# Latent attention with scores computed once, and a transpose by VectorE and DMA in place of the second scores

### Which function is being tuned?

```python
def _L0_attn_ref(x_bld, Wq, Wkv_down, Wk_up, Wv_up, Wout):
    q_blhd = jnp.einsum('bld,dhk->blhk', x_bld, Wq)
    latent_bll = jnp.einsum('bld,dc->blc', x_bld, Wkv_down)
    k_blhd = jnp.einsum('blc,chk->blhk', latent_bll, Wk_up)
    v_blhd = jnp.einsum('blc,chk->blhk', latent_bll, Wv_up)
    attn = jnp.einsum('bqhd,bkhd->bhqk', q_blhd, k_blhd) / jnp.sqrt(HD)
    attn = softmax(where(key <= query, attn, neg_inf), axis=-1)
    y_blhd = jnp.einsum('bhqk,bkhd->bqhd', attn, v_blhd)
    return jnp.einsum('bqhd,hdo->bqo', y_blhd, Wout)

xn = _layernorm(x)
s = _L0_attn_ref(xn, ...)
g = _silu(_L0_ffn_ref(xn, ...))
return x + s * g
```

### Which lines change?

Only the attention stage changes. Scores are computed once, as [query, key], with the causal mask added by four small matmuls. ScalarE exponentiates them with the row maximum as bias and sums each row in the same instruction; VectorE takes the reciprocal; GpSimd scales the probabilities. To have keys on the partitions, VectorE transposes 32x32 blocks and SyncE issues sixteen transfers per unit that carry blocks between partition groups. There are 96 units now: with query tiles 0 to 3, 8 heads each, with tiles 4 to 7, 4 heads each; pairs of heads within them are numbered k. Chunks of tokens are 256 instead of 512. The plan is made by a small simulation with a cost for each event; of its functions only lines are shown here. Removed lines are left out of the diff: they are the parts `scores`, `shifts`, `step`, `weigh`, `totals`, `exps`, `guess`, `divide`, `largest`, `rows`, `normalise` and `add` of the kernel before.

```diff
 NC = N // CH
 SB = 4
 QN = SB * NC
+QS = 5
+TZ = 2
+NZ = NT // TZ
+Z = B * NZ
 TC = CH // P
 DH = 64
 LH = 8
...
+    LONG = NT // 2
+    COST = (1.604, 2.082, 2.254, 2.792, 3.198, 3.737, 4.276, 3.949)
+    RANK = {
+        "pe": {"latent": -43.48, "values": -12.13, "query": -12.95, "scores": -4.48, "weigh": 0.22, "wout": 30.6,
+              "back": 42.59},
+        "act": {"split_x": -19.3, "latent": -29.32, "values": -25.55, "query": -26.21, "exp": 0.83,
+              "evacuate": 25.55, "gate": 0.13},
+        "dve": {"latent": -30.34, "query": -62.48, "largest": -5.28, "share": 7.33, "blocks": 6.74, "gate": 1.49,
+              "back": 48.62},
+        "pool": {"split_x": -20.09, "scale": -2.99, "divide": 29.98},
+        "sp": {"xn": -40, "f": 11, "x": 27.5, "move": 8.69, "store": 37.94},
     }
...
+        self.units = [(b, t, r) for b in range(B) for c in range(NZ) for r in range(4 if c * TZ >= self.LONG else 2)
+                      for t in range(c * TZ, (c + 1) * TZ)]
...
+    def count(self, u):
+        return 2 if self.units[u][1] >= self.LONG else 4
...
+        if kind == "move":
+            return 0.6 * 16
...
+    def arrange(self):
+
+
+        self.program = {engine: [] for engine in self.queues}
+        self.bank, self.before = {}, {}
...
+        mx = sb("g_mx", [P, 2, 4, 2])
+        sm = sb("g_sm", [P, 2, 4, 2])
+        rl = sb("g_rl", [P, 2, 4, 2])
+        even = sb("g_pp", [P, WIDE])
+        BT = sb("g_bt", [P, 2, 4, WIDE // 4])
+        PT = sb("g_turned", [P, 2, 4, WIDE // 4])
...
+                def move(u):
+
+                    sp.wait_ge(s["blocks"], 2 * first[u + 1])
+                    if u >= 2:
+                        sp.wait_ge(s["pv"], u - 1)
+                    for i in range(4):
+                        for j in range(4):
+                            sp.dma_start(PT[32 * j:32 * j + 32, u % 2, i, 0:run(u)], BT[32 * i:32 * i + 32, u % 2, j, 0:run(u)]
+                                         ).then_inc(s[f"pt{u % 2}"], 16)
+
...
+                def scores(k, banks):
+
+                    u, p = pairs[k]
+                    b, t, r = units[u]
+                    z, tok = tile(u)
+                    jp, n = r * plan.count(u) + p, keys(u)
+                    at = GP // 2 * z + jp // 2
+                    if k == 0:
+                        pe.wait_ge(s["cut"], 4)
+                    pe.wait_ge(s["qlo"], at + 1)
+                    pe.wait_ge(s["latlo"], z + 1)
+                    blocks = [(c, min(n - c, CH)) for c in range(0, n, CH)]
+                    for c, w in blocks:
+                        o = lambda a: scored(k, a)[:, c:c + w]
+                        for i, (q_, l_) in enumerate(((qh, lath), (qh, latl), (ql, lath))):
+                            for a in range(2):
+                                rows = slice(64 * a, 64 * a + 64)
+                                last = pe.matmul(o(a), q_[rows, at % QS, jp % 2, tok], l_[rows, b % 2, c:c + w], start=(i == 0),
+                                                 stop=(i == 2 and c + w < n), skip_group_check=True)
                     for i in range(2):
                         for a in range(2):
                             rows = slice(64 * a, 64 * a + 64)
+                            last = pe.matmul(scored(k, a)[:, n - P:n], eye[rows, i, :], cut[rows, i, :], start=False,
+                                             stop=(i == 1), skip_group_check=True)
                     last.then_inc(s["sc"], 1)
 
+                def weigh(u, i, bank):
+
+                    b, t, r = units[u]
+                    some = range(t + 1) if t == 0 else range((t + 2) // 2) if i == 0 else range((t + 2) // 2, t + 1)
                     if i == 0:
+                        pe.wait_ge(s[f"pt{u % 2}"], MOVED * (u // 2 + 1))
+                        pe.wait_ge(s["v"], tile(u)[0] + 1)
+                    turned = PT[:, u % 2, :, 0:run(u)].rearrange("p i (h a r q) -> p h a r i q", a=2, r=t + 1, q=32)
+                    for c in some:
                         for a in range(2):
+                            o = ps[64 * a:64 * a + 64, bank, 0:plan.count(u) * P].rearrange("p (h i q) -> p h i q", i=4, q=32)
+                            last = pe.matmul(o, latV[:, b % 2, c, :], turned[:, :, a, c, :, :], start=(c == 0), stop=(c == t),
+                                             skip_group_check=True)
+                    if some[-1] == t:
+                        last.then_inc(s["pv"], 1)
...
+                def exps(k, a):
+
+                    u, p = pairs[k]
+                    act.wait_ge(s["mx"], 2 * k + a + 1)
+                    if u == 1 and p == 0 and a == 0:
+                        act.wait_ge(s["glo"], 2)
                         act.wait_ge(s["olo"], 1)
+                    if u >= 2 and p == 0 and a == 0:
+                        act.wait_ge(s["blocks"], 2 * first[u - 1])
+                        act.wait_ge(s["rl"], first[u - 1])
+                    act.activation(probs(k, a), scored(k, a), ACT.Exp, bias=mx[:, u % 2, p, a:a + 1],
+                                   accum_out=sm[:, u % 2, p, a:a + 1]).then_inc(s["ex"], 1)
...
+                def largest(k, a):
+
+                    u, p = pairs[k]
+                    dve.wait_ge(s["sc"], k + 1)
+                    if u >= 2 and p == 0 and a == 0:
+                        dve.wait_ge(s["ex"], 2 * first[u - 1])
+                    if plan.long(k):
+                        dve.tensor_reduce(mx[:, u % 2, p, a:a + 1], scored(k, a), AX_X, ALU.max, negate=True
+                                          ).then_inc(s["mx"], 1)
                     else:
+                        at = plan.bank["scores", k][0]
+                        dve.tensor_reduce(mx[:, u % 2, p, :], ps[:, at:at + 2, 0:keys(u)], AX_X, ALU.max, negate=True
+                                          ).then_inc(s["mx"], 2)
...
+                def share(k):
+                    u, p = pairs[k]
+                    dve.wait_ge(s["ex"], 2 * (k + 1))
+                    if u >= 2 and p == 0:
+                        dve.wait_ge(s["scaled"], first[u - 1])
+                    dve.reciprocal(rl[:, u % 2, p, :], sm[:, u % 2, p, :]).then_inc(s["rl"], 1)
+
+                def blocks(k, a):
+
+                    u, p = pairs[k]
+                    n = 1 if plan.long(k) else 2
+                    dve.wait_ge(s["scaled"], k + 1)
+                    if u >= 2 and p == 0 and a == 0:
+                        dve.wait_ge(s[f"pt{u % 2}"], MOVED * (u // 2))
+                    R = units[u][1] + 1
+                    to = BT[:, u % 2, :, 0:run(u)].rearrange("p j (h r q) -> p h r j q", r=R, q=32)
+                    dve.transpose(to[:, 2 * p + a:2 * p + a + n],
+                                  probs(k, a, n).rearrange("p (h r j q) -> p h r j q", r=R, j=4, q=32)).then_inc(s["blocks"], n)
...
+                def scale(k):
+
+                    u, p = pairs[k]
+                    pool.wait_ge(s["rl"], k + 1)
+                    view = probs(k, 0, 2).rearrange("p (a n) -> p a n", a=2)
+                    pool.tensor_tensor(view, view, rl[:, u % 2, p, :].unsqueeze(2).to_broadcast([P, 2, keys(u)]), ALU.mult
+                                       ).then_inc(s["scaled"], 1)
...
                 def divide(u):
+                    z, tok = tile(u)
+                    n = plan.count(u)
+                    j = slice(units[u][2] * n, (units[u][2] + 1) * n)
+                    view = ctxu[:, u % NCU, 0:n * P].rearrange("p (j q) -> p j q", j=n)
+                    pool.wait_ge(s["ev"], u + 1)
+                    if z:
+                        pool.wait_ge(s["wo"], KD * z)
+                    pool.tensor_copy(ch[:, j, tok], view).then_inc(s["chi"], 1)
                     pool.wait_ge(s["chi"], u + 1)
+                    pool.tensor_tensor(cl[:, j, tok], view, ch[:, j, tok], ALU.subtract).then_inc(s["clo"], 1)
```

More of the change, by code:

```diff
@@ L1164, in stage_g @@
         weights = two("g_wq", [P, KD, GH * DH]) + two("g_wo", [P, GP, D]) + two("g_wk", [P, KD, 2 * DH])
-        consts = (sb("g_mask", [P, CH]), sb("g_sel", [P, P], F32R), sb("g_pick", [P, 4]), sb("g_ones", [P, DH]))
+        consts = (sb("g_eye", [P, 2, P], F32R), sb("g_cut", [P, 2, P], F32R))
         attend_g(nc, s, over, first_in, x, xnorm, state, out, ident, ps, weights, consts)
 class Plan:
[L1173 to L1184, removed]
-    }
@@ L1186 @@
[L1186 to L1190, removed]
-    def __init__(self):
[L1194 to L1213, removed]
@@ L1237, in part @@
[L1237 to L1270, removed]
@@ new lines @@
+    READERS = {"latent": ("dve", "latent"), "values": ("act", "values"), "query": ("dve", "query"),
+               "weigh": ("act", "evacuate"), "wout": ("dve", "gate"), "back": ("dve", "back")}
+    def __init__(self):
+        self.units = [(b, t, r) for b in range(B) for c in range(NZ) for r in range(4 if c * TZ >= self.LONG else 2)
+                      for t in range(c * TZ, (c + 1) * TZ)]
```

(204 more changed lines are left out.)

512 lines of the change are left out of this document (219 added, 293 removed).

### What does the profiler show before the change?

How to read it: one execution, slowest core, us unless ns; L and a number is a source line. 1 busy time by engine, 2 the same in 40 slices (tenths; PEclk the granted TensorE clock), 3 DMA queues, 4 the chain that set the end, 5 groups by cost and what they waited for, 6 DMA issues and landing times. The chain is left out here.

```text
span 2496.5 us, 41531 instructions
## 1 busy us (share of the span) xinstructions
PE 2322.5 (93%) x14800; PEld 1589.3 (64%) x14800; DVE 1669.2 (67%) x3183; ACT 1330.3 (53%) x2570; POOL 1466.4 (59%) x1145
## 2 busy tenths in 40 slices
PE   5579999999899999999987999999999999999997
PEld 4467777777677777777765556555555555555553
DVE  5687777777778877777633875576665775566661
ACT  3356665667556676666634453455444453455343
POOL 2566565766457565666621475765668475765675
PEclk8689999999899999999988999999999999999998
DMA  8343333333333333333231000101000000100000
GB/s 274 88 113 74 81 100 96 85 84 75 95 91 105 87 84 87 88 91 86 73 95 49 1 9 1 35 1 34 1 10 25 25 10 1 35 1 26 1 26 9
DMA packets 117577, 146.86 MB, mean 59 GB/s; under 512 B 27432, under 2 KB 68732, under 8 KB 116348
## 3 DMA queue, kind: packets, MB, share of 16 engines
q1 hardware_dynamic: 117372, 144.21, 21.5%
HBM read 56.04 MB, written 20.97 MB: 31 GB/s over the span
## 5 line engine op out<-in xcount | busy, mean ns | idle before, releaser
L1563 ACT ACTIVATE g_pt<-ps 128x1024 f32<-128x1024 f32 x288 | 295.0, 1024 | 383.1 <-PE ps L1436 382.3
L1766 POOL TENSOR_TENSOR g_total<-g_total,g_pt 128x1024 f32<-128x1024 f32 x168 | 400.8, 2386 | 103.4 <-ACT g_pt L1563 95.4
L1671 DVE TENSOR_REDUCE g_most<-ps 128x2 f32<-128x1024 f32 (+3 forms) x256 | 262.4, 1025 | 98.4 <-PE ps L1407 93.4
L847 ACT ACTIVATE l_pp<-ps,l_mx 128x256 f32<-128x256 f32 (+1 forms) x512 | 228.4, 463 | 169.2 <-DVE l_mx L984 169.2
L1448 PE MATMUL ps<-g_pt,g_latV 128*64 128x512 f32 x1152 | 307.6, 613 | 0.0
L1123 POOL TENSOR_TENSOR l_pp<-l_pp,l_rl 128x1024 f32<-128x1024 f32 (+1 forms) x128 | 229.3, 1792 | 88.7 <-DVE l_rl L992 88.7
L1140 POOL TENSOR_TENSOR l_act_lo<-l_u,l_act_hi 114x512 fp32r<-114x512 f32 x96 | 125.4, 1306 | 161.7 <-ACT l_act_hi L897 161.6
L1667 DVE TENSOR_TENSOR ps<-ps,g_mask 128x256 f32<-128x256 f32 x256 | 109.8, 429 | 142.1 <-PE ps L1407 140.8
L984 DVE CUSTOM_DVE_ANT_0 ps<-ps,l_mask 128x256 f32<-128x256 f32 (+1 forms) x512 | 188.1, 438 | 7.7 <-PE ps L696 7.7
L1763 POOL TENSOR_TENSOR g_total<-g_pt 128x1024 f32<-128x1024 f32 x56 | 133.4, 2382 | 97.3 <-PE ps L1459 54.8
L102 PE MATMUL ps<-l_wqkv_hi,l_x_hi 128*128 128x512 f32 x384 | 168.2, 438 | 18.2 <-POOL l_x_lo L1093 13.1
(11 more groups left out here) (207 smaller groups left out, 6069.8 us busy)
## 6 DMA issues: line engine op xcount, KB each, us to landing
l_pt<-l_bt SPq DMA_DIRECT2D x1024, 64.0 KB, 2.0
l_tab<-turns SPq DMA_DIRECT2D x64, 128.0 KB, 2.2
f_xtok<-in_L_attn_x_bld_dram SPq DMA_DIRECT2D x4, 1024.0 KB, 12.5
xnorm<-f_xT SPq DMA_DIRECT2D x4, 1024.0 KB, 5.3
l_xw<-xnorm SPq DMA_DIRECT2D x8, 512.0 KB, 5.3
mid<-l_xw SPq DMA_DIRECT2D x8, 512.0 KB, 3.1
l_xw<-mid SPq DMA_DIRECT2D x8, 512.0 KB, 5.3
state<-l_xw SPq DMA_DIRECT2D x8, 512.0 KB, 3.1
```

The costliest lines, as they stand in the source:

```text
L847: act.activation(PP[:, i % NP, at, 0:n], ps[:, bank + a, jj * 2 * P:jj * 2 * P + n], ACT.Exp, bias=mx[:, g % 2, h, at:at + 1], scale=-1.0, ...
L1563: act.activation(PT[:, i % NPT, :, :], ps[:, bank:bank + 2, :], ACT.Exp).then_inc(s["ex"], 1)
L1671: dve.tensor_reduce(to, ps[:, bank:bank + 2, 0:n], AX_X, ALU.max, negate=True).then_inc(s["mx"], 1)
L1766: pool.tensor_tensor(to, to, here, ALU.add).then_inc(s["sum"], 1)
```

### What were the times without the change?

| | value |
|---|---|
| median of 3 runs | 2503.53 us (2496.7 to 2506.64) |
| profiled execution | 2498.26 us, span 2496.5 us |
| PE busy | 2322.5 us (93%) |
| DVE busy | 1669.2 us (67%) |
| ACT busy | 1330.3 us (53%) |
| POOL busy | 1466.4 us (59%) |
| DMA queue q1 | 117372 packets, 144.21 MB, 21.5% of 16 engines |
| mean granted TensorE clock | 0.964 |
| chain that ended last | PE 44%, POOL 1%, others near 0% |

### Faster or slower?

The kernel now needs 1.6% less time.

| | before | after |
|---|---|---|
| median | 2501.49 us (4 runs) | 2459.01 us (2456.93 to 2465.97, 4 runs) |
| ratio | | 0.9835, 95% interval 0.9806 to 0.9864 |
| span of the profiled execution | 2496.5 us | 2455.9 us |
| mean granted TensorE clock | 0.964 | 0.917 |

The account below looks back on a forecast made before the run. SyncE's queue was taken to bound the attention stage: 934 us of issues, loads and stores, 20 to 90 for waits, 15 before and 25 after, about 1,028; 1357 + 1028 = 2385 us, range 2335 to 2450.

Parts of the forecast that it names:

- That TensorE would stop bounding the stage: Attention stage: TensorE, alone the bound before, saves 300 to 350 us, masks give back 60 to 80, leaving 760 to 800.
- VectorE was put at 750 us: Attention stage: VectorE loses masking, normalising and shift rows, gains transposes; about 640 us, with splits and the rest 750.
- GpSimd at 690: Attention stage: GpSimd's scaling at 1.79 us per 1024 elements is 516 us, with the divisions about 690.
- That SyncE's queue would become the longest resource: Attention stage: SyncE's 1,536 issues moving probabilities take 906 us, 934 with loads and stores, longer than any other resource.
- the price of an issue: SyncE's block transfers: one issue takes 0.59 us, as in the earlier layers' same move, and lands 2.0 us later.
- An allowance on top: Attention stage: 20 to 90 us added for groups of query tiles 3 and 7 and two alternating buffers' little slack.
- The strongest way to end slower: Two-buffer loop overlaps badly, TensorE's clock falls: 12.5 us for each of 96 groups, about 2,600 us; slower overall 0.05.

### Why was the prediction wrong?

The changed kernel took 2459.0 us instead of 2501.5. The direction was right; the gain was 42 us where 118 were forecast. The main cause is the length of SyncE's queue: 1,536 block transfers, sixteen for each of 96 units of work, at 0.665 us from one start to the next are 1,021 us of a stage of 1,099.

- **That TensorE would stop bounding the stage: right; its size was not.** The forecast was that dropping the second scores, the shift products and the column sums frees 300 to 350 us of TensorE, that the masks give back 60 to 80, and that 760 to 800 us are left. Over the whole stage, before and after (window and length in us; busy time and count of matmuls, weight loads, VectorE, ScalarE and GpSimd; clock, share of the transfer engines, GB/s):

```profile
1357.00:2496.00 1139.00, 1114.52 (x6992) 636.68 (x6992) 716.75 (x1040) 530.51 (x664) 707.44 (x368) 0.99 0.05 15
```

```profile
1357.00:2455.00 1098.00, 881.22 (x7035) 672.32 (x7034) 777.19 (x1139) 512.20 (x1271) 682.10 (x463) 0.89 0.64 153
```

  TensorE's busy time fell from 1,114.5 to 881.2 us, by 233 us. The two terms make a net saving of 220 to 290 us, which holds this; but taken from 1,114.5 us they leave about 825 to 895 us, so the 760 to 800 us don't follow from the forecast's own terms. VectorE was put at 750 us and took 777, GpSimd at 690 and took 682. All are far below the 1,060 us from SyncE's first block transfer to its last, so this did not decide the outcome, and leaving out the newly added mask products moved the kernel by only 8 us, to 2450.8 us.
- **That SyncE's queue would become the longest resource: right, and the main cause of the outcome.** SyncE issued from 1374 to 2434 us and waited 4.2 us in 1,000. With two of the sixteen transfers of each unit cut into halves, the same bytes in 18 issues, the kernel took 2580.0 us, 121 us more for 192 further issues; with half the bytes in the same number of issues it took 2451.1 us.
- **The step that failed is the price of an issue.** The forecast was "One issue takes 0.59 us", so that 1,536 are 906 us. That was the median duration of the instruction, not the distance from one start to the next. Each issue is followed by a gap of 0.045 us in the mean (69 us in all), and 3.8% of them take over 0.7 us, up to 2.1 us, which lifts the mean duration from 0.59 to 0.62 us (46 us in all). Measured, the distance is 0.665 us: 1,021 us instead of 906, 115 more. The profile of before had it: its line of the layers' transfers, narrowed to a few microseconds, has five issues starting from 599.7 to 602.2 us, which is 0.63 us apart, and all starts of that line within groups of sixteen are 0.658 us apart in the mean.
- **An allowance on top hid half of the error, by luck.** The forecast added 54 us (the middle of 20 to 90) for groups that cost an engine more than their move and for the little slack of two alternating buffers. The full queue showed 4 us of waits in 1,000. With the price of 0.665 us and the allowance the same sum gives 2,500 us; without the allowance it gives about 2,446, near the 2,459 measured.
- **A second step failed unseen: what stands behind the issues.** The longest other engine was put at 760 to 800 us, so that nothing near 1,000 us was looked for beside SyncE. With eight of sixteen issues left out the kernel still took 2390.9 us. A newly planned order with the same eight issues gave 2269.7 us. So 121 us of that floor went with the fixed order of the engines' work, which had been planned for 9.6 us per group. The new order came with a higher granted clock: from 1400 to 2200 us 0.97 with TensorE busy 94% of the time, instead of 0.92 and 86%. In the stage the same 7,040 products kept TensorE busy 821 us instead of 864, so of the 121 us about 43 are in its busy time and the rest in its idle time. What remains of the floor with the new order was not taken apart.
- **The strongest way to end slower, that a group pays for its issues, their landing and the transposes in turn: not seen.** In the changed kernel VectorE's transposes waited 47.6 us for the moves to land between 1400 and 2400 us, but SyncE waited only 2.3 us for VectorE. The granted clock did fall in the stage, from 0.99 to 0.89, without setting its end.

The remedy follows from both limits, and most of the gain needs the pair. Moving three of sixteen issues to ScalarE without a new order gave 2429.3 us; with an order planned for it 2353.1 us. Moving four without one gave 2492.0 us, slower than moving none, and with one 2416.0 us. A new order with all issues left on SyncE gave 2488.4 us, 29 us slower than the old one. Each of these orders is one try; the one split that was tried with two new orders gave 2353.1 and 2357.7 us.

The Trainium skill, "Perfetto Trace Analysis", section "DMA Instruction — HWDGE (DVE, Sync)", says that the reported window of such an instruction starts once its semaphores are satisfied and leaves fetch and decode outside. The 0.04 us behind each issue agrees with that. The Trainium skill, "DMA: Bandwidth & Descriptors", section "Issuing engines are not separate DMA queues", says that issuing from several engines saves only sequencer time, which is "usually small relative to the DMA itself". That time on the sequencer is what there was to save agrees with the runs. One issue, 0.62 us, is also shorter than the 2.2 us to its landing; but the next issue starts 0.634 us later, so landings overlap one another and issues of one queue don't, and 1,021 us of them set the end here.

### What carries over to other kernels?

Price a queue of transfers by the distance from start to start in a stretch where it never waits, and not by the duration of one issue: over 1,536 issues the difference was 115 us. When work moves from a full engine to many small transfers, count the issues of a single queue first, and test that count by a dose (a few transfers cut in two, the same bytes). A fixed order is fitted to one bottleneck: change the split of the work and the order together, and measure: two orders that the plan's own forecast put 42 us apart, 4% of the stage, took the same time.

### What did the runs show of the hardware that was not expected?

- One issue of a 32-row transfer costs 0.634 us from start to start in the median, the same within 0.002 us for 1 to 4 KB per row, and 0.665 us in the mean with the long ones. Halving the bytes changed the mean to 0.657 us.
- With SyncE alone issuing, 3 to 4% of the issues take over 0.7 us, up to 2.2 us, whatever the bytes; what they wait for stays open.
- With ScalarE issuing too, SyncE's issues stretch. Over 0.7 us took 3.8% of SyncE's issues with ScalarE issuing none, 8.3% with two of sixteen, 11.9 to 13.9% with three and 15.2 to 16.0% with four; the mean distance on SyncE rose from 0.665 to 0.682, 0.697 to 0.706 and 0.718 to 0.721 us. With four of sixteen on ScalarE, 23 to 25% of the SyncE issues that overlap one of ScalarE's in time are this long, and 10% of the others. So four issues moved away saved SyncE 2.0 us per group and not 2.7.
